# Last two token tiles with row and slot buffers of their own, the plan split around the last slots, and the first expert tile's rows loaded without the plan

## The chip, the cores and the metric

One core of a Trainium2 chip. The metric is the device time of one execution in microseconds (us), the median of the runs; a profiled execution gives the trace. A core has five engines with programs of their own: TensorE (PE: matmuls and transposes), VectorE (DVE), ScalarE (ACT), GpSimd (POOL) and SyncE (SP, which only issues DMAs here). They wait for each other through semaphores.

## What is computed

Two networks follow each other over T = 2048 tokens of width 256, in float32. The first norms each token, applies gains and shifts picked by ids and by three small condition networks, and runs a two-layer MLP with a layer norm. The second is a mixture of eight experts: each token goes to the two experts with the highest gate.

```
h = _ln(x, pw_g[pathway_ids], pw_b[pathway_ids])
h = _ln(h, cp_g[compartment_ids], cp_b[compartment_ids])
...
cat = jnp.concatenate([w[0] * h, w[1] * t, w[2] * m, w[3] * n, w[4] * r, w[5] * s], axis=-1)
y = _ln(silu(cat @ int_W1 + int_b1) @ int_W2 + int_b2, int_g, int_be)
...
probs = softmax(y @ w_gate.T);  topw, topi = top_k(probs, 2);  topw = topw / sum(topw)
out = sum over the two experts e of  topw_e * ((silu(y @ w1[e].T) * (y @ w3[e].T)) @ w2[e].T)
return x + out
```

## The kernel before

**Token stage.** The 2048 tokens are 16 tiles (`NTOK`) of 128. All engines run `pipeline(engine, step, 0, NTOK + 4, HEAD, TAIL)`: step n works on several tiles at once, each piece with a lag. The first 6 steps and the last 6 (14 to 19) are written out, those between are a hardware loop. The order inside a step is fixed in each engine's `step`, so an engine that waits holds up all that follows it. For tile i the end of the chain is: PE `project` (L1329), DVE `stats_y` (L979 to L986), POOL `root_y` (L546, result `r_y`), DVE `bias_y` (L992, `nm_y`), ACT `norm_y` (L684), PE `flip_y` (L1316), ACT `affine_y` (L671), PE `logits` (L1337), DVE `route` (L1009 to L1028: best two experts, one-hots, running counts `seen`), POOL `exp_gap` (L546, result `q_`), PE `rank` (L1344, L1345), DVE `slots` (L1039 to L1053: the two weights and the two destination rows) and POOL `scatter` (L572: two indirect DMAs that write the tile's 128 rows to `routed_rows` in HBM, once for each chosen expert).

**Row buffers.** What `scatter` sends lies in `y_rows`, two buffers by the tile's parity: the normed row (copied in twice by ACT, `copy_rows`, L691), the token's number (DVE, `number_rows`, L997) and the weight (`slots`, L1043 and L1050). The destination rows lie in `slot`, also two buffers. So `number_rows` and `copy_rows` of tile i first wait until both scatters of tile i - 2 have landed (`s_scat`). In step n, DVE runs `slots` of tile n - 4, then `number_rows` of n - 3, then `stats_y` of n - 2 side by side with `route` of n - 3, then `bias_y` of n - 2, then one `rest_of_unit` (L1060). POOL runs `scatter` of n - 4, `root_y` of n - 2 and `exp_gap` of n - 3, in this order.

**The seam between the stages.** After the last `route`, PE adds up the counts of all experts, and DVE makes the plan: `count_tiles` (before `slots` of the last tile, in step 19) gives the rows at which each expert's region ends (`tail_i`, 2 steps, `TAILS`) and the tiles of each expert (4 steps); after the pipeline 10 more steps give the expert and the first row of each of up to 39 tiles (`tile_exp`, `tile_row`), each step waiting for the one ahead. SP and ACT then write padding behind each expert's rows (`pad_regions`, L401). SP waits for the whole plan, for all scatters and for the padding of region 0, reads `tile_row[0]` into a register and loads the first expert tile's 128 rows into `xs` (`load_xs`, L486 to L492); the second tile's follow. PE waits for the plan and then transposes the first rows (`flip_in`, L1387).

**Expert stage.** 32 to 39 tiles of 128 rows, each with the weights of its expert: PE `gate_up` and `down` (L1378 to L1380, three products each since values are split into a float16 and a bfloat16 part), ACT `silu`, `round_h`, `affine_xs`, `round_xs`, DVE `rest_of_xs` (L1146), `hidden`, `rest_of_h`, `weigh`. The weights are split the same way, in 48 units of 896 columns: ACT rounds a unit (L732), DVE (L1060) or POOL (L614) takes the rest. A unit is rounded in place of one two back, so ACT waits for DVE. Eleven units are done in the token stage, nine at the seam (`units_left`: five on DVE ahead of `rest_of_xs` of tile 0, four after it), and the others beside the first seven expert tiles.

**Memory.** The buffers of both stages share one tensor, `both`. In the token stage its first 512 columns are `x_t` and the next 1024 `pw` (the rows that `gather_pw` fetches, last read by DVE for tile 15 in step 14); in the expert stage columns 0 to 515 are `xs`, and `xf` follows.

## Time and profile before

| | |
|---|---|
| median of 3 runs | 471.83 us (470.83 to 473.33) |
| the profiled execution, as timed | 475.75 us |
| its span in the trace | 473.9 us |
| PE busy | 393.0 us, 83% |
| DVE busy | 275.0 us, 58% |
| ACT busy | 240.2 us, 51% |
| POOL busy | 172.9 us, 36% |
| mean granted TensorE clock | 0.933 |
| first product of the expert stage | starts at 182.06 us |

The profiled execution took 1.85 us more than its span, and 3.9 us more than the median of the runs. Busy shares are means over both stages: PE is nearly full in the expert stage (49 to 50 of each 50 us from 250 to 450 us) and idle in most of the time between 156 and 182 us, the seam. So a wait at the seam has to be read there and not from the shares.

### The profile page before, as it was taken

Reading aid. Unit: us, or ns where it says so; the run is one execution under the profiler, and the core shown is the slowest. Engines: PE = TensorE matmul, PEld = TensorE weight load, DVE = VectorE, ACT = ScalarE, POOL = GpSimd, SP = SyncE. Lnnn points to the kernel's source line nnn. Section 1 sums busy time; section 2 is a strip of 40 time slices with the busy share of each in tenths; the row PEclk is TensorE's granted clock in tenths of the full one; section 3 lists DMA queues with packets and bytes.
Section 4 is the critical chain, followed back from the end, with each engine's and each line's share of the span. In section 5 each row is a group of like instructions: output and inputs, shape, how many; then the busy total and the mean of one; then the engine's idle time right before and its main releaser. Section 6 shows DMA issues by size and latency. Waiting matters only on the chain.

```text
span 473.9 us, 10753 instructions
## 1 busy us (share of the span) xinstructions
PE 393.0 (83%) x2531; PEld 272.2 (57%) x2532; DVE 275.0 (58%) x898; ACT 240.2 (51%) x494; POOL 172.9 (36%) x176
## 2 busy tenths in 40 slices
PE   4547988999999306887888999999999999999962
PEld 2235777887787202554545666666676666666641
DVE  1547778778876387786874454454454454453520
ACT  2622657667765347766863444444444444343520
POOL 3352367777755421345542112212212212212121
PEclk9768899999999656899999999999999999999986
DMA  7962568789778824345436556556556556557581
GB/s 238 335 229 45 173 217 262 234 284 281 238 249 278 301 100 156 70 83 72 72 63 120 90 97 120 99 85 121 99 86 119 102 90 112 106 85 111 90 99 16
DMA packets 93971, 69.03 MB, mean 146 GB/s; under 512 B 71032, under 2 KB 88457, under 8 KB 93563
## 3 DMA queue, kind: packets, MB, share of 16 engines
q1 hardware_dynamic: 85338, 55.07, 46.2%
q0 software_dynamic: 8032, 13.15, 14.3%
q10 hardware_dynamic: 576, 0.53, 0.3%
q8 instruction: 10, 0.16, 0.2%
q14 instruction: 15, 0.11, 0.1%
HBM read 39.86 MB, written 12.36 MB: 110 GB/s over the span
## 4 chain that ended last, share of the span: by engine, by line
PE 52%; issue 13%; POOL 10%; DVE 9%; DMA 9%; ACT 4%; SPq 2%; POOLq 1%; DVEq 0%; ACTq 0%
PE bank L1378 15%; PE bank L1379 15%; PE bank L1380 15%; POOL routed_rows L572 3%; DMA both<-both 3%; DMA routed_rows<-both,slot 3%; POOL both L541 2%; DMA both<-routed_rows 2%; PE bank L1387 2%; POOL r_y L546 1%; ACT w_all L732 1%; POOL pw_idx L538 1%; DVE both L1146 1%; PE bank L1236 1%; ACT both L768 1%
## 5 line engine op out<-in xcount | busy, mean ns | idle before, releaser
L1378 PE MATMUL bank<-w_all,both 128*128 x576 | 175.3, 311 | 18.4 <-DVE both L1146 7.3
L1379 PE MATMUL bank<-w_all,both 128*128 x576 | 176.8, 310 | 0.0
L1380 PE MATMUL bank<-w_all,both 128*128 x576 | 174.9, 310 | 0.0
L606 POOL DMA_INDIRECT out_rows<-both,tok x36 | 57.7, 1602 | 187.0 <-DVE both L1175 177.5
L1378 PEld LDWEIGHTS bank<-w_all,both 128*128 128x128 f16 x576 | 56.8, 99 | 50.2 <-issue 25.8
L759 ACT CAST both<-both 128x512 f16<-128x512 f32 x72 | 40.7, 565 | 82.1 <-DVE both L1154 64.1
L1159 DVE TENSOR_TENSOR both<-both 128x512 bf16<-128x512 f32 x72 | 49.1, 681 | 49.9 <-ACT both L759 49.9
L1154 DVE TENSOR_TENSOR both<-both,bank 128x512 f32<-128x512 f32 x72 | 44.3, 615 | 55.2 <-PE bank L1380 54.4
L1380 PEld LDWEIGHTS bank<-w_all,both 128*128 128x128 bf16 x576 | 57.1, 99 | 27.1 <-issue 1.5
L1379 PEld LDWEIGHTS bank<-w_all,both 128*128 128x128 f16 x576 | 56.8, 99 | 26.5 <-issue 1.0
L752 ACT ACTIVATE both<-bank 128x512 f32<-128x512 f32 x72 | 38.9, 540 | 45.8 <-PE bank L1380 45.8
L732 ACT CAST w_all<-w_all 128x896 f16<-128x896 f32 (+1 forms) x48 | 44.9, 938 | 8.5 <-DVE w_all L1060 7.1
L1298 PE MATMUL bank<-w_all,both 128*128 128x256 f32 x192 | 47.5, 385 | 0.0
L1060 DVE TENSOR_TENSOR w_all<-w_all 128x896 bf16<-128x896 f32 (+1 forms) x38 | 42.1, 1116 | 2.3 <-ACT w_all L732 1.3
L572 POOL DMA_INDIRECT routed_rows<-both,slot x32 | 31.9, 998 | 18.4 <-DVE slot L1053 10.2
L1298 PEld LDWEIGHTS bank<-w_all,both 128*128 128x128 f32 x192 | 35.5, 191 | 4.2
L614 POOL TENSOR_TENSOR w_all<-w_all 128x896 bf16<-128x896 f32 x10 | 21.2, 2120 | 30.7 <-ACT w_all L732 30.7
L768 ACT ACTIVATE both<-bank,ln_gb 128x128 f32<-128x128 f32 x74 | 29.6, 449 | 1.9 <-PE bank L1387 1.9
L1146 DVE TENSOR_TENSOR both<-both 128x256 bf16<-128x256 f32 x37 | 18.9, 510 | 18.3 <-ACT both L775 18.1
L1387 PE MATMUL bank<-ident,both 128*128 128x128 f32 x74 | 14.9, 284 | 14.2 <-DMA both<-routed_rows 14.2
L1387 PEld LDWEIGHTS bank<-ident,both 128*128 128x128 f32 x74 | 10.3, 145 | 22.7 <-issue 16.4
L1175 DVE TENSOR_SCALAR both<-bank,weight 128x256 f32<-128x256 f32 x36 | 17.2, 478 | 8.8 <-PE bank L1380 8.7
(150 smaller groups left out, 495.8 us busy)
## 6 DMA issues: line engine op xcount, KB each, us to landing
w_all<-in_w_exp SPq DMA_DIRECT2D x16, 1008.0 KB, 5.5
both<-routed_rows SPq DMA_DIRECT2D x38, 129.0 KB, 2.1
w_all<-in_w_exp SPq DMA_DIRECT2D x2, 2048.0 KB, 10.8
both<-in_x_t SPq DMA_DIRECT2D x16, 128.0 KB, 2.3
out_rows<-w_all SPq DMA_DIRECT2D x16, 128.0 KB, 5.1
w_all<-in_x SPq DMA_DIRECT2D x2, 768.0 KB, 12.7
w_all<-in_w_exp SPq DMA_DIRECT2D x1, 1280.0 KB, 6.0
both<-both SPq DMA_TRANSPOSE x72, 3.2
```

The lines of the kernel that those rows point to most:

```text
L572: nc.gpsimd.indirect_dma_start(routed, bass.IndirectOffsetOnAxis(ap=slot[i.parity][:, k:k + 1], axis=0), y_rows[:, i.parity, k, :], None). ...
L606: nc.gpsimd.indirect_dma_start(out, bass.IndirectOffsetOnAxis(ap=tok[t.parity][:, 0:1], axis=0), yo[:, t.parity, :], None, compute_op=ALU. ...
L732: nc.scalar.copy(w_hi[:, bass.ds(u.at(2 * I), I)], w_all[:, bass.ds(u.at(I, SHIFT * I), I)]).then_inc(split_hi, 1)
L752: nc.scalar.activation(sg[h], bank[2 * h][:, 0:n], ACT.Silu).then_inc(sg_done[h], 1)
L759: nc.scalar.copy(hsp[h].bitcast(F16)[:, 0:n], hh[h]).then_inc(hi_done[h], 1)
L1060: nc.vector.tensor_tensor(w_lo[:, bass.ds(u.at(2 * I, I), I)], w_all[:, bass.ds(u.at(I, SHIFT * I), I)], w_hi[:, bass.ds(u.at(2 * I), I)], ...
L1154: nc.vector.tensor_tensor(hh[h], sg[h], bank[2 * h + 1][:, 0:width[h]], ALU.mult).then_inc(h_done[h], 1)
L1159: nc.vector.tensor_tensor(hsp[h].bitcast(BF16)[:, n:2 * n], hh[h], hsp[h].bitcast(F16)[:, 0:n], ALU.subtract).then_inc(lo_done[h], 1)
L1298: last = mm(o, cat[:, p, n, :], w_in[:, c, :], start=False, stop=(n == 5))
L1378: mm(o, x_hi, w(w_hi, 0), start=first, stop=False)
L1379: mm(o, x_hi, w(w_lo, 1), start=False, stop=False)
L1380: return mm(o, x_lo, w(w_hi, 0), start=False, stop=last)
```

## The change

Five edits at the seam; line numbers behind it are 16 to 18 higher.

- Tiles 14 and 15 take their rows from `last_rows`, laid over `pw` and the first 8 columns behind it, and their destination rows from two small tensors, `last_slot`. So `number_rows` and `copy_rows` no longer wait for scatters for these two tiles.
- In step 17 POOL runs `root_y` of tile 15 before `scatter` of tile 13.
- The plan's third to sixth steps move behind `slots` of the last tile (`count_on`).
- SP loads the first expert tile's rows from row 0 of `routed_rows` without reading the plan; the wait for the plan comes after it, ahead of the second tile's load. The waits for the scatters and for region 0's padding stay.
- PE waits for the plan after the first `flip_in` instead of before it.

```diff
--- before.py
+++ after.py
@@ -220,6 +220,7 @@
         cat = share(2 * 6 * P).rearrange("p (b c t) -> p b c t", b=2, t=P)
         yn = share(2 * D).rearrange("p (b d) -> p b d", b=2)
         y_rows = share(2 * K * ROW).rearrange("p (b k r) -> p b k r", b=2, k=K)
+        last_rows = both[:, 2 * D:2 * D + 2 * K * ROW].rearrange("p (b k r) -> p b k r", b=2, k=K)
         st_a = sb("st_a", [P, 10])
         r_a = sb("r_a", [P, 1])
         st_y = sb("st_y", [P, 10])
@@ -239,6 +240,18 @@
         pos_k = sb("pos_k", [P, K, E])
         slot_f = sb("slot_f", [P, K])
         slot = [sb(f"slot{p}", [P, K], I32) for p in range(2)]
+        last_slot = [sb(f"last_slot{p}", [P, K], I32) for p in range(2)]
+
+        def of_last(i):
+            return isinstance(i.pair, int) and i.at() >= NTOK - 2
+
+        def rows_of(i):
+
+            return last_rows[:, i.parity] if of_last(i) else y_rows[:, i.parity]
+
+        def slot_of(i):
+            return last_slot[i.parity] if of_last(i) else slot[i.parity]
+
 
 
 
@@ -477,7 +490,6 @@
             sp.wait_ge(out_mm, NTOK)
             load_late(1)
             pad_regions(sp, 0, 2)
-            sp.wait_ge(plan_step, PLAN)
             sp.wait_ge(s_spare, 16)
             for p in range(2):
                 sp.wait_ge(s_scat[p], 16 * K * NTOK // 2)
@@ -491,10 +503,11 @@
                     sp.sem_inc(relay_s, 1)
                 sp.dma_start(xs[:, t.parity, :], routed[bass.ds(row, P), :]).then_inc(s_xs[t.parity], 16)
 
-            for n in range(2):
-
-                sp.wait_ge(s_tail[n], 16)
-                load_xs(Tile(0, n))
+            sp.wait_ge(s_tail[0], 16)
+            sp.dma_start(xs[:, 0, :], routed[0:P, :]).then_inc(s_xs[0], 16)
+            sp.wait_ge(s_tail[1], 16)
+            sp.wait_ge(plan_step, PLAN)
+            load_xs(Tile(0, 1))
             load_late(2)
             pad_regions(sp, 4, 6)
             for e in range(2, E):
@@ -570,8 +583,8 @@
                 pool.sem_inc(relay_p, 1)
                 for k in range(K):
                     nc.gpsimd.indirect_dma_start(
-                        routed, bass.IndirectOffsetOnAxis(ap=slot[i.parity][:, k:k + 1], axis=0),
-                        y_rows[:, i.parity, k, :], None).then_inc(s_scat[i.parity], 16)
+                        routed, bass.IndirectOffsetOnAxis(ap=slot_of(i)[:, k:k + 1], axis=0),
+                        rows_of(i)[:, k, :], None).then_inc(s_scat[i.parity], 16)
 
             pool.wait_ge(pro_v, VARX)
             power(rstd_x[:, 0:FIRST], var_x[:, 0:FIRST], minus_half[:, 0:FIRST], pro_p)
@@ -587,7 +600,10 @@
             nc.gpsimd.tensor_tensor(w_x, w_x, w_in[:, 8:10, :], ALU.add).then_inc(pro_p, 1)
 
             def step(n):
-                for lag, work in ((2, gather_pw), (1, root_a), (-4, scatter), (-2, root_y), (-3, exp_gap)):
+                works = (2, gather_pw), (1, root_a), (-4, scatter), (-2, root_y), (-3, exp_gap)
+                if isinstance(n.pair, int) and n.at() == NTOK + 1:
+                    works = (-2, root_y), (-4, scatter), (-3, exp_gap)
+                for lag, work in works:
                     if n.plus(lag).inside(NTOK):
                         work(n.plus(lag))
                 for k, (first, last) in enumerate(GROUPS):
@@ -685,10 +701,10 @@
 
             def copy_rows(i):
                 act.wait_ge(yn_done, i.at(1, 1))
-                if not i.is_first(2):
+                if not i.is_first(2) and not of_last(i):
                     act.wait_ge(s_scat[i.parity], i.pair * (16 * K))
                 for k in range(K):
-                    last = nc.scalar.copy(y_rows[:, i.parity, k, 0:D], yn[:, i.parity, :])
+                    last = nc.scalar.copy(rows_of(i)[:, k, 0:D], yn[:, i.parity, :])
                 last.then_inc(row_step, 1)
 
             norm_x(Tile(0, 0))
@@ -992,9 +1008,9 @@
                 nc.vector.tensor_scalar(nm_y[:], st_y[:, 6:7], -1.0, r_y[:], ALU.mult, ALU.mult).then_inc(nmy_done, 1)
 
             def number_rows(i):
-                if not i.is_first(2):
+                if not i.is_first(2) and not of_last(i):
                     dve.wait_ge(s_scat[i.parity], i.pair * (16 * K))
-                nc.vector.tensor_copy(y_rows[:, i.parity, :, D + 1],
+                nc.vector.tensor_copy(rows_of(i)[:, :, D + 1],
                                       token_id[:, bass.ds(i.at(), 1)].broadcast_to([P, K])).then_inc(id_step, 1)
 
             def route(i):
@@ -1033,24 +1049,24 @@
                     dve.wait_ge(slot_step, i.at(SLOTN, n))
                 def s(ins):
                     ins.then_inc(slot_step, 1)
-                p = i.parity
+                rows = rows_of(i)
                 dve.wait_ge(rank_mm, i.at(1, 1))
                 dve.wait_ge(q_done, i.at(1, 1))
                 s(nc.vector.tensor_scalar(den[:], q_[:], 1.0, None, ALU.add))
                 s(nc.vector.tensor_tensor(pos[:], bank[7][:, 0:E], region_e, ALU.add))
                 yield
                 w(1)
-                s(nc.vector.reciprocal(y_rows[:, p, 0, D:D + 1], den[:]))
+                s(nc.vector.reciprocal(rows[:, 0, D:D + 1], den[:]))
                 w(2)
                 for k in range(K):
                     s(nc.vector.tensor_tensor_reduce(out=pos_k[:, k, :], in0=pos[:], in1=oh[:, k, :], scale=1.0, scalar=0.0,
                                                      op0=ALU.mult, op1=ALU.add, accum_out=slot_f[:, k:k + 1]))
                 yield
                 w(3)
-                s(nc.vector.tensor_tensor(y_rows[:, p, 1, D:D + 1], q_[:], y_rows[:, p, 0, D:D + 1], ALU.mult))
+                s(nc.vector.tensor_tensor(rows[:, 1, D:D + 1], q_[:], rows[:, 0, D:D + 1], ALU.mult))
                 yield
                 w(5)
-                s(nc.vector.tensor_copy(slot[p][:], slot_f[:]))
+                s(nc.vector.tensor_copy(slot_of(i)[:], slot_f[:]))
 
             def rest_of_unit(u):
 
@@ -1098,6 +1114,7 @@
                 plan(nc.vector.tensor_tensor(tail_i[:], cnt[:], region_e[0:1, :], ALU.add))
                 assert planned[0] == TAILS
 
+            def count_on():
                 plan(nc.vector.tensor_scalar(cnt_i[:], cnt[:], float(P - 1), float(P), ALU.add, ALU.max))
                 plan(nc.vector.tensor_scalar(cnt_i[:], cnt_i[:], 7, None, ALU.logical_shift_right))
                 plan(nc.vector.tensor_copy(ntile[:], cnt_i[:]))
@@ -1121,6 +1138,7 @@
 
             pipeline(dve, step, 0, NTOK + 4, HEAD, TAIL)
 
+            count_on()
             ended, tiles = (gate_s[0:1, n * E * NT:(n + 1) * E * NT].rearrange("o (t e) -> o t e", e=E) for n in range(2))
             plan(nc.vector.tensor_tensor(ended, t_num[:, :, None].broadcast_to([1, NT, E]),
                                          t_end[:, None, :].broadcast_to([1, NT, E]), ALU.is_ge))
@@ -1365,8 +1383,6 @@
             mm(bank[5][:, 0:E], ones[:], seen[:, NTOK % 2, :], start=True, stop=True).then_inc(rank_mm, 1)
 
 
-            pe.wait_ge(plan_step, PLAN)
-
             def expert_of(t):
                 return pe.value_load(tile_exp[0:1, bass.ds(t.at(), 1)], min_val=0, max_val=E - 1)
 
@@ -1435,6 +1451,7 @@
                     down(before_t, e_b, 1)
 
             flip_in(Tile(0, 0))
+            pe.wait_ge(plan_step, PLAN)
             pipeline(pe, expert_step, 0, LEAST, 2, 0)
             n = tile_count(pe)
             tiles_needed(pe, n, expert_step)
```

POOL, from `root_y` of step 16 to the last scatter. `r_y` and `q_` are the results of `root_y` and `exp_gap`, and the number of a slot buffer is the tile's parity. Before:

```order
L546 TENSOR_TENSOR r_y<-st_y,minus_half 128x1 [waits ly_step]
L546 TENSOR_TENSOR q_<-euler,gap 128x1 [waits top_step]
L572 DMA routed_rows<-both,slot1 17536x258 [waits id_step,slot_step,row_step]
L572 DMA routed_rows<-both,slot1 17536x258
L546 TENSOR_TENSOR r_y<-st_y,minus_half 128x1 [waits ly_step]
L546 TENSOR_TENSOR q_<-euler,gap 128x1 [waits top_step]
L572 DMA routed_rows<-both,slot0 17536x258 [waits id_step,slot_step,row_step]
L572 DMA routed_rows<-both,slot0 17536x258
L546 TENSOR_TENSOR q_<-euler,gap 128x1 [waits top_step]
```

The same stretch in the change:

```order
L559 TENSOR_TENSOR r_y<-st_y,minus_half 128x1 [waits ly_step]
L559 TENSOR_TENSOR q_<-euler,gap 128x1 [waits top_step]
L559 TENSOR_TENSOR r_y<-st_y,minus_half 128x1 [waits ly_step]
L585 DMA routed_rows<-both,slot1 17536x258 [waits id_step,slot_step,row_step]
L585 DMA routed_rows<-both,slot1 17536x258
L559 TENSOR_TENSOR q_<-euler,gap 128x1 [waits top_step]
L585 DMA routed_rows<-both,last_slot0 17536x258 [waits id_step,slot_step,row_step]
L585 DMA routed_rows<-both,last_slot0 17536x258
L559 TENSOR_TENSOR q_<-euler,gap 128x1 [waits top_step]
```

`root_y` of tile 15 now stands ahead of the two scatters of tile 13; `exp_gap` of tile 14 still stands behind them.

DVE, step 19, from the last `route` to the plan's later part. Before:

```order
L1028 TENSOR_TENSOR seen<-seen,oh_sum 128x8 [waits rank_mm,top_step]
L1060 TENSOR_TENSOR w_all<-w_all 128x896 [waits split_hi]
L1097 COPY cnt<-bank5 1x8 [waits rank_mm]
L1098 TENSOR_TENSOR tail_i<-cnt,small 1x8 [waits plan_step]
L1101 TENSOR_SCALAR cnt_i<-cnt 1x8 [waits plan_step]
L1102 TENSOR_SCALAR cnt_i<-cnt_i 1x8 [waits plan_step]
L1103 CAST ntile<-cnt_i 1x8 [waits plan_step]
L1104 SCALAR_TENSOR_TENSOR t_end<-ones,ntile 1x8 [waits plan_step]
L1039 TENSOR_SCALAR den<-q_ 128x1 [waits q_done,rank_mm,plan_step]
```

In the change:

```order
L1044 TENSOR_TENSOR seen<-seen,oh_sum 128x8 [waits rank_mm,top_step]
L1076 TENSOR_TENSOR w_all<-w_all 128x896 [waits split_hi]
L1113 COPY cnt<-bank5 1x8 [waits rank_mm]
L1114 TENSOR_TENSOR tail_i<-cnt,small 1x8 [waits plan_step]
L1055 TENSOR_SCALAR den<-q_ 128x1 [waits q_done,rank_mm,plan_step]
```

The four steps now follow the last tile's `slots`, ahead of the plan's ten others.

SP, the loads of the first two expert tiles' rows. Before:

```order
L486 TENSOR_LOAD tile_row [waits s_scat1,s_scat0,s_tail0,s_spare,plan_step]
L486 ISA x2
L492 ISA
L492 DMA both<-routed_rows 128x258
L486 TENSOR_LOAD tile_row [waits s_tail1]
```

In the change:

```order
L507 DMA both<-routed_rows 128x258 [waits s_scat1,s_tail0,s_scat0,s_spare]
L498 TENSOR_LOAD tile_row [waits plan_step,s_tail1]
L498 ISA x2
L504 ISA
L504 DMA both<-routed_rows 128x258
```

The register read ahead of the first load is gone, and the wait for the plan stands at the second tile.

## Rows read from the trace of the kernel before

**Rows 1.** The page: the span, and the granted clock in 40 slices of 11.85 us.
```profile
span 473.9 us, 10753 instructions
...
PEclk9768899999999656899999999999999999999986
```

**Rows 2.** Waits between 140 and 185 us: engine, line, releaser; us, times, longest.
```profile
DVE both L997 <- DMA routed_rows<-both,slot: 8.3, 3, 4.4
...
SPq L483 <- DMA routed_rows<-both,slot: 5.0, 1, 5.0
```

**Rows 3.** The chain of waits that ended last, at the seam: start, us, what.
```profile
156.74 9.33 DMA routed_rows<-both,slot
...
172.59 3.79 DMA routed_rows<-both,slot
...
177.25 2.02 DMA both<-routed_rows
```

**Rows 4.** Timeline, step 16: start us, us, engine, line, operation [idle before <- releaser].
```profile
151.32 0.17 DVE L1009 MAX8 top<-bank 128x8 f32<-128x8 f32 x1 [0.77 <-PE bank L1337]
...
152.09 0.57 POOL L546 TENSOR_TENSOR r_y<-st_y,minus_half 128x1 f32<-128x1 f32 x1 [0.70 <-DVE st_y L986]
...
152.70 0.21 DVE L992 TENSOR_SCALAR nm_y<-st_y,r_y 128x1 f32<-128x1 f32 x1
```

**Rows 5.** Timeline, step 17 and the logits of tile 15.
```profile
154.38 0.17 DVE L1053 CAST slot<-slot_f 128x2 int32<-128x2 f32 x1
...
155.36 0.52 PE L1337 MATMUL bank<-wgate,w_all 128*128 128x8 f32 x4
155.40 1.03 POOL L572 DMA_INDIRECT routed_rows<-both,slot  x1 [2.08 <-DVE slot L1053]
...
158.95 0.17 DVE L997 COPY both<-small 128x2 f32<-128x2 f32 x1 [4.40 <-DMA routed_rows<-both,slot]
...
160.86 0.21 DVE L992 TENSOR_SCALAR nm_y<-st_y,r_y 128x1 f32<-128x1 f32 x1
...
163.31 1.02 PE L1337 MATMUL bank<-wgate,w_all 128*128 128x8 f32 x4 [0.90 <-ACT w_all L671]
```

**Rows 6.** Timeline, route of tile 15 to the end of the plan.
```profile
166.23 0.17 DVE L1009 MAX8 top<-bank 128x8 f32<-128x8 f32 x1
...
167.51 1.08 DVE L1060 TENSOR_TENSOR w_all<-w_all 128x896 bf16<-128x896 f32 x1
...
167.68 1.35 POOL L546 TENSOR_TENSOR q_<-euler,gap 128x1 f32<-128x1 f32 x1 [1.81 <-DVE seen L1028]
...
168.51 0.15 DVE L1097 COPY cnt<-bank 1x8 f32<-1x8 f32 x1
...
169.67 0.15 DVE L1039 TENSOR_SCALAR den<-q_ 128x1 f32<-128x1 f32 x1
...
171.25 1.03 POOL L572 DMA_INDIRECT routed_rows<-both,slot  x1 [2.23 <-DVE slot L1053]
...
173.56 0.14 DVE L1136 CAST n_tiles<-t_end 1x1 int32<-1x1 f32 x1
173.90 5.44 DVE L1060 TENSOR_TENSOR w_all<-w_all 128x896 bf16<-128x896 f32 x5 [0.19 <-DVE n_tiles L1136]
```

**Rows 7.** Timeline, the padding that ACT issues, and DVE's first work on expert rows.
```profile
169.84 3.58 ACTq L401 DMA_DIRECT2D routed_rows<-pad_rows  x4
...
181.38 0.43 DVE L1146 TENSOR_TENSOR both<-both 128x256 bf16<-128x256 f32 x1 [2.04 <-ACT both L775]
```

**Rows 8.** Groups of the page: busy us, mean ns of one, idle before.
```profile
L1159 DVE TENSOR_TENSOR both<-both 128x512 bf16<-128x512 f32 x72 | 49.1, 681 | 49.9 <-ACT both L759 49.9
```

**Rows 9.** Timeline, one instruction of that group, beside a POOL subtraction.
```profile
187.78 1.50 DVE L1159 TENSOR_TENSOR both<-both 128x512 bf16<-128x512 f32 x1 [0.68 <-ACT both L759]
```

**Rows 10.** The page's DMA issues: KB of each, median us to landing.
```profile
w_all<-in_w_exp SPq DMA_DIRECT2D x2, 2048.0 KB, 10.8
```

**Rows 11.** One stretch: us, busy of PE, PEld, DVE, ACT, POOL, granted clock, DMA share, GB/s.
```profile
192.00:194.00 2.00, 2.00 (x7) 0.72 (x5) 1.42 (x2) 1.69 (x3) 1.74 (x1) 0.52 0.26 77
```

## The prediction, made before the changed kernel ran

> **What bounds the kernel now.** I read the page first. Its clock line, slices of 11.85 us, shows TensorE granted its full 2.4 GHz up to about 154 us, its low level of 1.2 GHz through most of 154 to 190 us, and the full one again for nearly all the rest [rows 1]. That dip is the seam between the two stages: PE does almost nothing from 156 to 182 us. The expert stage behind it starts when its first rows have come and follows its own pace, so time taken out of the seam comes off the total unless something gives it back.
>
> The list of waits around the seam names two on the scatters [rows 2]: DVE's `number_rows` (8.3 us in 3 waits, the longest 4.4; ACT's `copy_rows` waits beside it) and SP ahead of the first expert rows (5.0 us). The chain of waits says which of them end last: 9.33 us for a scatter of tile 13, issued at 156.74 us, and 3.79 us for the last scatter, then the load of 2.02 us [rows 3]. The timeline places them. In step 17 DVE waits 4.40 us for the scatters of tile 12, until 158.95 us, only to write token numbers into their buffer; `stats_y` of tile 15 and `route` of tile 14 stand behind that wait, though PE had finished tile 14's logits at 155.36 + 0.52 = 155.88 us [rows 5]. In step 18 it waits for tile 13's scatter, 156.74 + 9.33 = 166.07 us, and `route` of tile 15 begins at 166.23 us, though its logits were there at 163.31 + 1.02 = 164.33 us [rows 5, 6]. All that follows hangs on it: the last scatter, the padding, the plan and the first rows.
>
> **The buffers, step 17.** Without the wait DVE is held by PE instead. In step 16, where no scatter is late, MAX starts 0.15 us behind its logits, at 151.32 us; `root_y` starts 0.77 us after MAX and takes 0.57 us, and `nm_y` starts 1.38 us after MAX [rows 4]. From 155.88 us this gives MAX 156.03, `root_y` 156.80 to 157.37, and `nm_y` at 157.41 where it was at 160.86 us [rows 5]: 3.45 us earlier. The path from there to tile 15's logits is unchanged and on PE still at the low clock, 163.31 + 1.02 - 160.86 = 3.47 us, so they end at 160.88 instead of 164.33 us.
>
> **POOL's order.** `root_y` of tile 15 runs ahead of tile 13's scatters; otherwise it would stand behind them. The two took 155.40 to 157.70 us (1.03 us each way, 0.3 between; the second starts at 156.74 us by the chain) [rows 3, 5]. In the new order they run from about 157.55 to 159.85 us, and `exp_gap` of tile 14 from 159.87 to 160.42 us. Its `slots` starts 0.1 us later, and from there to the scatter's issue takes what it did for tile 15, 171.25 - 169.67 = 1.58 us [rows 6]. So tile 14's scatters run from 162.10 to 164.40 us and `exp_gap` of tile 15 from 164.43 to 164.98 us. In the old order `root_y` would end near 158.3 and `exp_gap` of tile 14 near 158.9 us: the logits of tile 15 come 0.9 us later, its `slots` 1.5 us earlier, and the last scatter at about the same time. I cost this edit at nothing, between 0.4 us either way.
>
> **Step 18 and the split plan.** DVE ends `slots` of tile 14 at 161.25 us and starts `route` of tile 15 at 161.40 us, 4.83 us earlier than 166.23. The unit (1.08 us) and the count follow with the same spacing, so `cnt` starts at 168.51 - 4.83 = 163.68 and `tail_i` ends at 164.01 us [rows 6]. Now POOL is what is late: `slots` of tile 15 needs `q_` from 164.98 us and starts at 165.08 instead of 169.67 us. The four plan steps that were moved took about 0.8 us between `tail_i` and 169.67 us. Left in place they would end at 164.8 us, before `q_`: their move is worth nothing here, though it would have given 0.6 us before, where `q_` ended at 167.68 + 1.35 = 169.03 us. They go behind `slots`, so the plan ends at 165.81 + 0.8 + 3.4 = 170.0 us, 3.7 us earlier than 173.70.
>
> **The first rows.** The last tile's scatters are issued 1.58 us after 165.08 us: 166.66 and 168.00 us, before 171.25 and 172.59 us. Landed takes another 3.79 us [rows 3]: 171.8 us. The plan is done by then and no longer asked; the register read goes too, so the load is issued at about 171.95 us instead of 177.25 us [rows 3], 5.3 us earlier, of which 4.6 us are the buffers and 0.7 us the read. PE's wait for the plan, moved behind `flip_in`, costs and gives nothing: the plan is 4 us ahead of the rows. ACT's padding (3.58 us [rows 7]) moves with `tail_i` and a rounding that waits for the same unit, so it stays as far ahead of the load as it was.
>
> **What is late next.** DVE subtracts five units ahead of expert work, 5.44 us [rows 6], now 170.2 to 175.6 us. The expert rows reach it at 181.38 - 5.3 = 176.1 us [rows 7]. That cover is thin, 0.5 us: any further gain before it would be lost to the units, and so the gain is bounded near 5.8 us. Behind it all engines keep their order and their counts; the stage shifts as a whole.
>
> **Sum.** 475.75 - 5.2 = 470.5 us for the execution that was profiled. It stood 3.9 us above the median, so against 471.83 us I forecast **466.6 us**, a gain of 1.1%. A measurement of this kernel can tell about 0.5%, 2.4 us, from no change.
>
> **A port shared by DVE and POOL.** `q_` of tile 15 took 1.35 us where such an operation takes 0.57 us; DVE's L1060 ran beside it [rows 4, 6]. DVE's L1159 took 1.50 us beside a POOL subtraction, mean 0.68 us [rows 8, 9]. In the new order the scatters of tiles 13 and 14 (157.55 and 162.10 us) run beside an L1060 (about 157.8 and 162.7 us); before, none stood there, and all 22 records of L572 in the trace last 0.96 to 1.03 us. If POOL is held until such an L1060 is over, each adds up to 1.1 us on POOL's path: a gain of 3.1 us, 468.7 us. For: both cases above are delays of that kind. Against: a scatter's instruction reads little of the tensor itself. The Trainium skill (SBUF — State Buffer, "SBUF: two separate sides") calls the port pair an exclusive lock and says that descriptors made on GpSimd can't be written while VectorE holds it; by that rule the time would be the 468.7 us of this rival.
>
> **Rival: the last scatter inherits the slow landing.** The scatter of tile 13 took 9.33 us to land beside a 2 MB weight transfer (L465, which goes out when tile 15's out projection is done, ahead of 156 us, and lands after 10.8 us [rows 10]); the last took 3.79 us with it gone [rows 3]. The transfer doesn't move, the scatters come 4.6 us nearer to it. At 9.33 us from 168.0 us the load goes out at 177.4 us: 472 us, no change. Against: it is over near 166.5 us, and the last scatter starts after that. Anything between is possible.
>
> **Rival: slower, by the clock.** In the first expert tiles, where PE has its work, it was granted the low level once more after a pause (0.52 of full in 192 to 194 us [rows 11]). Each us at that level costs half a us there. If the new phase of waits leads to a longer low stretch, it decides from some 15 us on (5.2 gained, 7.6 lost): with 18 us, two tiles and a half, the time is 475.6 us. For: the level followed a pause of PE both times. Against: the pattern of pauses behind the first rows is unchanged, so I expect the same dip, shifted.
>
> **That it doesn't do what it says** would be so if another wait ended last in steps 17 and 18. I have followed those that I found (PE's logits, POOL); the units that DVE owes are one more, and where they bind, the gain is the plan's 3.7 to 4 us, 468.0 us.
>
> **How the numbers follow.** The forecast as worked out: 0.62. The port: 0.16. The units: 0.05. The slow landing: 0.13. The clock: 0.04. The first three are faster than 469.47 us, so faster 0.83, same 0.13, slower 0.04. For the range I take the first three with a median's own uncertainty of some 1.2 us and the bound of 5.8 us below, 466.0 - 1.2 = 464.8 us; above, 468.7 + 1.2 = 469.9, and the nearer part of the slow landings, up to 470.6 us.
>
> **What would show it.** L1013 (before L997) no longer waits; MAX for tile 14 starts near 156.0 and for tile 15 near 161.4 us; L585's last two start near 166.7 and 168.0 us and land within 4 us; SP's first load (L507) near 172 us; DVE's L1164 near 176 us right behind the five units; first product near 176.8 us; the clock's second dip as short as before. A load that goes out later than 174 us, L585 longer than 1.1 us, or a low clock beyond the third expert tile would make it wrong.

## The result, and the profile after

| | before | changed |
|---|---|---|
| median of 20 runs | 473.15 us (470.07 to 476.05) | 470.36 us (467.13 to 474.96) |
| ratio, 95% interval | | 0.9949 (0.9926 to 0.9971) |
| the profiled execution, as timed | 475.75 us | 467.13 us |
| its span | 473.9 us | 465.3 us |
| mean granted TensorE clock | 0.933 | 0.946 |

The change is faster by 0.5%, 2.4 us; I had forecast 1.1%, 5.2 us. Two more sets of the same kernel later gave 0.9967 (0.9937 to 0.9997) and 0.9963 (0.9938 to 0.9989). By the medians the time came out 3.8 us above the 466.6 us that I forecast: 1.3 us because the kernel before had a median of 473.15 us here instead of 471.83 us, the rest because the gain is smaller. The waits that the buffers were to remove went as forecast; about half of the gain did not come.

The page of the changed kernel, first lines and the clock, against [rows 1]:

```profile
span 465.3 us, 10711 instructions
...
PEclk9669999999999657999999999999999999999996
```

The two profiled executions differ by 8.6 us, far more than the medians. So the spans may not be compared as they stand. I cut each in three: the **start**, to the end of tile 14's logits on PE; the **seam**, from there to the issue of the first expert load; the **rest**. The end of the start waits for nothing that was changed.

| profile | start | seam | rest |
|---|---|---|---|
| before, three profiles | 155.88, 155.60, 153.68 | 21.37, 21.03, 20.70 | 296.65, 296.57, 294.82 |
| changed, three profiles | 152.80, 153.79, 152.18 | 17.78, 17.16, 17.25 | 294.72, 294.95, 295.27 |

The seam is what the change works on: 21.03 us on average before, 17.40 us after, 3.6 us shorter. The waits on it, list of the changed kernel from 140 to 180 us, against [rows 2]:

```profile
PE bank L1355 <- DVE last_slot L1069: 3.4, 1, 3.4
...
DVE den L1055 <- POOL q_ L559: 3.2, 2, 2.9
...
DVE both L1013 <- DMA routed_rows<-both,slot: 0.7, 1, 0.7
```

DVE's waits for scatters fell from 8.3 to 0.7 us; the 0.7 us are at tile 13, which the change leaves alone. In their place stand two that I had no row for: DVE waits 2.9 us for `q_` of tile 14, and PE, ahead of tile 15's logits, waits 3.4 us for DVE's `slots` of tile 14. The timeline of the changed kernel from step 17 to the first expert rows, which answers to [rows 5 to 7]:

```profile
152.29 0.51 PE L1355 MATMUL bank<-wgate,w_all 128*128 128x8 f32 x4
...
152.96 0.17 DVE L1025 MAX8 top<-bank 128x8 f32<-128x8 f32 x1
...
153.78 0.54 POOL L559 TENSOR_TENSOR r_y<-st_y,minus_half 128x1 f32<-128x1 f32 x1 [3.55 <-DVE st_y L1002]
...
154.36 0.21 DVE L1008 TENSOR_SCALAR nm_y<-st_y,r_y 128x1 f32<-128x1 f32 x1
...
154.49 1.08 DVE L1076 TENSOR_TENSOR w_all<-w_all 128x896 bf16<-128x896 f32 x1
...
154.63 1.84 POOL L585 DMA_INDIRECT routed_rows<-both,slot  x1 [0.31 <-issue]
...
157.77 0.57 POOL L559 TENSOR_TENSOR q_<-euler,gap 128x1 f32<-128x1 f32 x1
158.45 0.15 DVE L1055 TENSOR_SCALAR den<-q_ 128x1 f32<-128x1 f32 x1 [2.88 <-POOL q_ L559]
...
159.32 0.99 PE L1355 MATMUL bank<-wgate,w_all 128*128 128x8 f32 x4 [3.41 <-DVE last_slot L1069]
...
160.47 0.17 DVE L1025 MAX8 top<-bank 128x8 f32<-128x8 f32 x1 [1.23 <-PE bank L1355]
...
161.37 0.97 POOL L585 DMA_INDIRECT routed_rows<-both,last_slot  x1 [0.30 <-issue]
...
161.76 1.08 DVE L1076 TENSOR_TENSOR w_all<-w_all 128x896 bf16<-128x896 f32 x1
...
162.35 0.92 POOL L559 TENSOR_TENSOR q_<-euler,gap 128x1 f32<-128x1 f32 x1
...
163.41 0.15 DVE L1055 TENSOR_SCALAR den<-q_ 128x1 f32<-128x1 f32 x1 [0.31 <-POOL q_ L559]
...
164.99 1.21 POOL L585 DMA_INDIRECT routed_rows<-both,last_slot  x1 [1.72 <-DVE last_slot L1069]
...
168.44 5.44 DVE L1076 TENSOR_TENSOR w_all<-w_all 128x896 bf16<-128x896 f32 x5 [0.19 <-DVE n_tiles L1154]
...
170.58 0.34 SPq L507 DMA_DIRECT2D both<-routed_rows  x1
...
174.68 0.42 DVE L1164 TENSOR_TENSOR both<-both 128x256 bf16<-128x256 f32 x1 [0.80 <-ACT both L791]
```

And the chain of waits, against [rows 3]:

```profile
166.50 3.93 DMA routed_rows<-both,last_slot
170.58 2.05 DMA both<-routed_rows
```

Tile 14's logits end at 152.80 us here. From that point:

| us after tile 14's logits | before | forecast | changed |
|---|---|---|---|
| `r_y` of tile 15 starts | 4.38 | 0.92 | 0.98 |
| tile 13's two scatters end | 1.82 | 3.97 | 4.94 |
| `q_` of tile 14 starts | 5.06 | 3.99 | 4.97 |
| `route` of tile 15 (MAX) | 10.35 | 5.52 | 7.67 |
| `slots` of tile 15 | 13.79 | 9.20 | 10.61 |
| last scatter issued | 16.71 | 12.12 | 13.70 |
| first expert load | 21.37 | 16.07 | 17.78 |

The first row is right to 0.1 us. One us is lost in tile 13's scatters, the first of which took 1.84 instead of 1.03 us, and another on the way to tile 15's `route`. I took this to the chip.

### The profile page after: what moved, and what is told of

The parts are those of the page before. It is cut to its first block, busy times and chain, and to the rows that moved or that the text cites. A ratio compares the mean times of both kernels' runs of the same rounds, so it can differ in the third digit from the quotient of the medians.

```text
span 465.3 us, 10711 instructions
## 1 busy us (share of the span) xinstructions
PE 387.5 (83%) x2496; PEld 270.0 (58%) x2532; DVE 275.7 (59%) x898; ACT 240.5 (52%) x494; POOL 173.9 (37%) x176
## 3 DMA queue, kind: packets, MB, share of 16 engines
HBM read 39.86 MB, written 12.36 MB: 112 GB/s over the span
## 4 chain that ended last, share of the span: by engine, by line
PE 51%; issue 13%; POOL 12%; DVE 10%; DMA 8%; ACT 4%; POOLq 1%; SPq 1%; DVEq 0%; ACTq 0%
PE bank L1396 15%; PE bank L1394 15%; PE bank L1395 13%; DMA both<-both 4%; POOL routed_rows L585 4%; POOL both L554 2%; PE bank L1403 2%; POOL r_y L559 2%; POOL q_ L559 2%; DMA both<-routed_rows 1%; DVE both L1164 1%; POOL pw_idx L551 1%; DVE both L1177 1%; PE bank L1262 1%; ACT w_all L748 1%
## 5 line engine op out<-in xcount | busy, mean ns | idle before, releaser
L1394 PE MATMUL bank<-w_all,both 128*128 x576 | 174.4, 309 | 17.3 <-DVE both L1164 9.0
L1396 PE MATMUL bank<-w_all,both 128*128 x576 | 174.1, 308 | 2.0 <-issue 0.2
L1395 PE MATMUL bank<-w_all,both 128*128 x541 | 162.5, 304 | 0.0
L1177 DVE TENSOR_TENSOR both<-both 128x512 bf16<-128x512 f32 x72 | 50.2, 697 | 49.5 <-ACT both L775 49.5
L585 POOL DMA_INDIRECT routed_rows<-both,slot x28 | 28.8, 1028 | 11.6 <-issue 7.8
L1164 DVE TENSOR_TENSOR both<-both 128x256 bf16<-128x256 f32 x37 | 18.9, 510 | 17.1 <-ACT both L791 17.0
L554 POOL DMA_INDIRECT both<-in_pw_tab,pw_idx x16 | 16.9, 1054 | 13.7 <-POOL pw_idx L551 13.7
```

What stands on the lines that cost most here:

```text
L585: nc.gpsimd.indirect_dma_start(routed, bass.IndirectOffsetOnAxis(ap=slot_of(i)[:, k:k + 1], axis=0), rows_of(i)[:, k, :], None).then_inc(s ...
L1177: nc.vector.tensor_tensor(hsp[h].bitcast(BF16)[:, n:2 * n], hh[h], hsp[h].bitcast(F16)[:, 0:n], ALU.subtract).then_inc(lo_done[h], 1)
L1394: mm(o, x_hi, w(w_hi, 0), start=first, stop=False)
L1395: mm(o, x_hi, w(w_lo, 1), start=False, stop=False)
L1396: return mm(o, x_lo, w(w_hi, 0), start=False, stop=last)
```

## Experiments

In all that follows the seam and its points are counted from the end of tile 14's logits, so that the start's spread does not enter. "Last scatter" is the issue of the second one of tile 15; from it to the load it took 3.0 to 4.7 us in these profiles, with the chance of the landing in it, so the last scatter is the sharper measure.

### The change again

> The changed kernel once more. I call the time from the end of tile 14's logits on PE to the issue of the first expert load the seam: 21.37 us before, 17.78 us in the first profile of the change, where I had forecast 16.07. Theory A (the seam sets the gain, and it is worth 3.6 us): the seam is 17.8 us again within 0.3, and the ratio to the kernel before is near 0.992. Theory B (part of the seam's gain is given back in the expert stage): the seam repeats, but the ratio is 0.995 or more and the stretch from the first load to the end is about 1 us longer than in the kernel before (296.65 us).

Ratio 0.9967 (0.9937 to 0.9997). All points of POOL and DVE fall within 0.02 us of the first profile (last scatter 13.70), the seam was 17.16 us, the rest 294.95 us. The ratio says B, the trace does not: the rest is no longer than before's. From the first load to DVE's first work on tile 33 (L1146, L1164) it took 254.35, 254.03 and 253.74 us in three profiles of before and 253.77, 253.69 and 254.50 us in three of the change. Nothing is given back there. In this execution the chain of waits at the seam does not go through the landing: it goes from `slots` of tile 15 through the plan to DVE's five units, which end 21.08 us after the logits, and the first expert rows are taken up at 21.24 us. The two paths lie that close together in the change.

### Before again

> The kernel before, unchanged, a second profile. From the logits of tile 14 to tile 33 of the expert stage it took 275.7 us in the first profile, and the change 271.6 and 270.9 us, 4 to 5 us less, while the timed ratios (0.9949 and 0.9967) say 2.4 and 1.6 us. Theory A (the first profile of before caught long scatter landings, 9.3 us for tile 13, and the usual wait is shorter): the waits of number_rows sum to 2 us less here, seam near 19.5 us. Rival (the seam of before is the same each time and only the first 50 us of the kernel vary): seam 21.4 us within 0.3 again.

> The kernel before, unchanged, a third profile, same expectations as for the second: theory A a seam near 19.5 us, rival 21.4 us within 0.3. The spread of the three tells how much of the change's gain depends on the execution.

Seams of 21.03 and 20.70 us; DVE waited 4.11 and 3.61 us, then 4.11 and 2.92 us for the scatters of tiles 12 and 13, where the first profile had 4.40 and 3.38 us. A is out, and the rival's 21.4 us within 0.3 is missed too: the seam varies by 0.7 us, and the first profile was 0.34 us above the mean. That much of my sum was luck of the profile that I read.

### One part at a time: the buffers, and POOL's order

The buffers alone:

> The change's row and slot buffers alone: POOL's order, the undivided plan and the first load with the plan as before. Theory A, by the rows of both profiles: nothing of the scatters is beside a unit's subtraction, PE's logits of tile 15 come after slots of tile 14 anyway; last scatter issued 12.5 us after tile 14's logits, seam 17.2 us, so the buffers give more alone (4.2 us) than all five edits together (3.6 us). Rival (all edits add up): seam 18.5 us or more, 0.7 us for the register read and more for the order.

```diff
-                works = (2, gather_pw), (1, root_a), (-4, scatter), (-2, root_y), (-3, exp_gap)
-                if isinstance(n.pair, int) and n.at() == NTOK + 1:
-                    works = (-2, root_y), (-4, scatter), (-3, exp_gap)
-                for lag, work in works:
+                for lag, work in ((2, gather_pw), (1, root_a), (-4, scatter), (-2, root_y), (-3, exp_gap)):
...
-            count_on()
...
-            sp.wait_ge(s_tail[0], 16)
-            sp.dma_start(xs[:, 0, :], routed[0:P, :]).then_inc(s_xs[0], 16)
...
+            for n in range(2):
+                sp.wait_ge(s_tail[n], 16)
+                load_xs(Tile(0, n))
```

Last scatter 12.51 us, seam 16.90 us, ratio 0.9934 (0.9905 to 0.9963): shorter than the change's seam. The buffers give 4.1 us alone, and the four other edits together take 0.5 us back (at the last scatter 1.2 us, of which the direct first load returns 0.7). The rival falls. The two ratios by themselves (0.9934 here, 0.9967 for the change in the same set) are too close to tell the kernels apart.

Only POOL's order put back:

> The change with POOL's old order in step 17 (scatter of tile 13 ahead of root_y of tile 15). Theory A (the new order puts two scatters beside DVE's subtractions and delays q of tile 14): seam 16.1 us, 1.7 us shorter than the change; tile 13's scatters 1.03 us each. Rival (the order is worth what it was made for, 0.9 us on the logits of tile 15): seam 18.5 us.

```diff
-                if isinstance(n.pair, int) and n.at() == NTOK + 1:
-                    works = (-2, root_y), (-4, scatter), (-3, exp_gap)
```

Last scatter 12.18 us, seam 16.01 us, ratio 0.9911 (0.9875 to 0.9947). A second set confirmed it:

> The change with POOL's old order, a second time. It is the fastest so far (ratio 0.9911, seam 16.01 us). Theory A (the seam sets it): seam 16.0 us within 0.3 and a ratio near 0.990, 1.5 us faster than the change. Rival (the first ratio was luck): a ratio of 0.995 or more.

Seam 15.62 us, a little below what A allowed, ratio 0.9922 (0.9891 to 0.9953). POOL's and DVE's stretch in the first of the two profiles:

```profile
152.37 1.03 POOL L585 DMA_INDIRECT routed_rows<-both,slot  x1 [2.15 <-DVE slot L1066]
...
153.71 0.96 POOL L585 DMA_INDIRECT routed_rows<-both,slot  x1 [0.31 <-issue]
...
154.69 0.57 POOL L559 TENSOR_TENSOR r_y<-st_y,minus_half 128x1 f32<-128x1 f32 x1
155.25 0.54 POOL L559 TENSOR_TENSOR q_<-euler,gap 128x1 f32<-128x1 f32 x1
155.30 0.21 DVE L1005 TENSOR_SCALAR nm_y<-st_y,r_y 128x1 f32<-128x1 f32 x1 [0.85 <-POOL r_y L559]
155.43 1.08 DVE L1073 TENSOR_TENSOR w_all<-w_all 128x896 bf16<-128x896 f32 x1
...
157.75 1.02 PE L1352 MATMUL bank<-wgate,w_all 128*128 128x8 f32 x4 [0.90 <-ACT w_all L684]
...
160.39 1.34 POOL L559 TENSOR_TENSOR q_<-euler,gap 128x1 f32<-128x1 f32 x1
```

Tile 13's scatters run while DVE has no subtraction, 1.03 and 0.96 us, and both small operations follow at once. `r_y` of tile 15 comes 0.9 us later than in the change, but `q_` of tile 14 2.5 us earlier, and `route` of tile 15 starts at 6.15 instead of 7.67 us. So the new order costs 1.5 us at the last scatter. With the old order tile 15's logits end 157.75 + 1.02 - 155.30 = 3.47 us after `nm_y` starts, as in the kernel before, and PE's wait ahead of them is on ACT (L684) and not on `slots` of tile 14.

### The wait for PSUM bank 7

PE's `logits` and `rank` both write bank 7, and `logits` of tile 15 waits until `slots` of tile 14 has read its ranks there.

> The change, with the logits of tile 15 in PSUM bank 0 instead of bank 7, so that they no longer wait until slots of tile 14 has read bank 7. Theory A (that wait held PE in the change, 1.2 us on route of tile 15, but POOL's scatter of tile 14 hides most of it): route of tile 15 starts 6.4 us after tile 14's logits instead of 7.67, q of tile 15 ends 0.3 us earlier, seam 17.4 us. Rival (the bank is the whole miss): seam 16.4 us.

```diff
-                if not i.is_first():
+                if not i.is_first() and not final(i):
                     pe.wait_ge(slot_step, i.at(SLOTN))
                 for f in range(DC):
-                    last = mm(bank[7][:, 0:E], y_t[:, f, :], wgate[:, f, :], start=(f == 0), stop=(f == DC - 1))
+                    last = mm(logit_bank(i), y_t[:, f, :], wgate[:, f, :], start=(f == 0), stop=(f == DC - 1))
```

```profile
159.53 1.03 POOL L591 DMA_INDIRECT routed_rows<-both,last_slot  x1 [1.69 <-DVE last_slot L1075]
...
159.93 1.08 DVE L1082 TENSOR_TENSOR w_all<-w_all 128x896 bf16<-128x896 f32 x1
...
161.87 0.57 POOL L565 TENSOR_TENSOR q_<-euler,gap 128x1 f32<-128x1 f32 x1
```

MAX of tile 15 starts at 6.34 instead of 7.67 us, as A had it, but the last scatter goes out at 13.36, only 0.34 us earlier: POOL is busy with tile 14's scatters until 9.53 us anyway, and what is won is that `q_` no longer runs beside the subtraction (0.57 instead of 0.92 us). The seam of 16.52 us looks like the rival's 16.4, but that is luck: the landing was short, 3.0 us. The bank wait is real and by itself worth a third of a us. This and the other runs with one profile each are read by such points, which in the change's three profiles agree within 0.02 us.

### POOL beside a DVE subtraction

> The change, with DVE's subtractions of the units in steps 17 and 18 (two of 38) replaced by a product of the same length with one input in SBUF instead of two, so these two units' low halves are not computed. Theory A (POOL is held by a DVE operation that reads two tensors in SBUF through the port they share): tile 13's first scatter takes 1.03 us instead of 1.84, q of tile 15 near 0.57 instead of 0.92 us, seam 0.8 to 1.2 us shorter than the change's 17.2 to 17.8. Rival (any DVE operation beside it holds it, or the 1.84 us come from something else in the new order): 1.84 us again and the same seam.

```diff
+                if other:
+                    nc.vector.tensor_scalar(w_lo[:, bass.ds(u.at(2 * I, I), I)], w_all[:, bass.ds(u.at(I, SHIFT * I), I)],
+                                            0.0, None, ALU.mult).then_inc(split_lo, 1)
+                    return
```

```profile
154.46 0.62 DVE L1077 TENSOR_SCALAR w_all<-w_all 128x896 bf16<-128x896 f32 x1
...
154.60 1.38 POOL L585 DMA_INDIRECT routed_rows<-both,slot  x1 [0.31 <-issue]
...
160.87 1.13 POOL L585 DMA_INDIRECT routed_rows<-both,last_slot  x1 [0.30 <-issue]
```

Neither expectation held. The replacement was not of the same length, it took 0.62 us, and it still held the scatter up, to 1.38 us. Laid side by side, a scatter that starts inside a DVE operation is longer than 1.03 us by nearly the part it overlaps: 0.94 us of overlap gave 0.81 us (the change, tile 13), 0.48 us gave 0.35 us (here). Tile 14's second scatter, which had started 0.39 us ahead of such a product, took 1.13 instead of 0.97 us. Last scatter 13.05 us, 0.65 us earlier than in the change, so at least that much of the price comes from POOL beside DVE's operations. The Trainium skill (SBUF — State Buffer, "Who interferes with whom") names both kinds: an operation with two inputs in SBUF, against a GpSimd instruction that reads SBUF, and one like `tensor_scalar` in a mode that uses both ports. It infers that an operation with two inputs leaves the making of descriptors alone; the trace agrees with the first and not with this, since the subtraction held the scatter to 1.84 us. Read with this inference, the page does not give the 468.7 us that the prediction took from it.

### A third order for POOL

> The change with tile 13's scatter in step 17 behind both small POOL operations (root_y of tile 15, exp_gap of tile 14, then the scatter). Theory A (POOL's queue is what is late in steps 17 and 18: q of tile 14 stands behind 3 us of scatters, and PE's logits of tile 15 wait for slots of tile 14): slots of tile 14 starts right behind DVE's unit, seam near 15 us, total 2.5 to 3 us faster than the change. Rival (the scatters themselves are the chain, so moving one back only delays the last): seam 17.8 us or more.

```diff
-                    works = (-2, root_y), (-4, scatter), (-3, exp_gap)
+                    works = (-2, root_y), (-3, exp_gap), (-4, scatter)
```

```profile
154.31 1.50 POOL L559 TENSOR_TENSOR q_<-euler,gap 128x1 f32<-128x1 f32 x1
...
154.33 1.08 DVE L1076 TENSOR_TENSOR w_all<-w_all 128x896 bf16<-128x896 f32 x1
...
166.94 5.44 DVE L1076 TENSOR_TENSOR w_all<-w_all 128x896 bf16<-128x896 f32 x5 [0.19 <-DVE n_tiles L1154]
...
172.43 0.42 DVE L1164 TENSOR_TENSOR both<-both 128x256 bf16<-128x256 f32 x1
```

Seam 15.31 us, as A expected, but ratio 0.9940 (0.9907 to 0.9974), which can't be told from the change's nor from the old order's, and is not the 2.5 to 3 us that A gave. `q_` of tile 14 now meets the subtraction itself (1.50 us) and tile 13's scatters push tile 14's back, so the last scatter is at 12.36 us, 0.2 us later than with the old order; the short seam comes from a landing of 2.8 us. And DVE's five units end at 166.94 + 5.44 = 172.38 us, so the first expert rows are taken up at 172.43 us, 4.48 us behind the load where it is 4.0 to 4.3 us else: here the units hold the rows, and a sooner load gains nothing.

The prediction set this bound at a fixed time. It moves: the units follow the plan, and the plan follows `slots` of tile 15. Where the plan is divided the units end 10.5 us after these `slots` start (10.61 and 21.08 us in the change, 9.08 and 19.56 in the old order, 9.26 and 19.73 here). What brings `slots` forward brings the units forward with it; only what is gained behind them, in the landing or the load, is cut off.

### The plan and the first load

> The change with the plan's four steps back ahead of slots of tile 15. Theory A (q of tile 15 ends 0.3 us behind tail_i, so only 0.3 us of the four steps' 0.8 is hidden): slots of tile 15 starts 11.15 us after tile 14's logits instead of 10.61, seam 0.5 us longer, 18.0 us. Rival (as I forecast: worth nothing, q is later than the plan): seam unchanged, 17.5 us.

```diff
-            def count_on():
...
-            count_on()
```

`slots` of tile 15 starts at 11.11 us, 0.5 us later, as A said; but the last scatter goes out at 14.03 us, only 0.33 us later, since it no longer runs beside a plan step with two inputs (1.03 us instead of 1.21 us). So the divided plan is worth 0.33 us at the last scatter in the change. It costs nearly as much at the units, since its four steps now stand behind `slots`: they end at 21.08 us in the change and at 20.77 us here. The seam, 17.60 us with a landing of 3.4, can't tell the two. With POOL's old order:

> The change with both POOL's old order and the undivided plan: what is left of it are the buffers and the first load without the plan. In the old order q of tile 15 ends at 8.9 us and slots starts at 9.08 us after tile 14's logits. Theory A: the four plan steps end at 9.6 us, slots of tile 15 starts 0.5 us later than with the divided plan, seam 16.2 to 16.4 us, ratio near 0.992. Rival (the divided plan is worth nothing): seam 15.8 us.

Last scatter 12.51 against 12.18 and 12.11 us, seam 16.67 us, ratio 0.9906 (0.9872 to 0.9941). Again 0.3 us, and in the time not to be told from the divided plan.

> The change with the wait for the plan and the register read back ahead of the first load, and PE's wait ahead of the first transposes. Theory A (the plan, done 15.5 us after tile 14's logits, is ahead of the landing, only the read shows): 0.6 to 0.7 us between landing and load, seam 18.1 us. Rival (the plan is the later one): seam 18.5 us or more.

```diff
+            sp.wait_ge(plan_step, PLAN)
             sp.wait_ge(s_spare, 16)
...
-            sp.dma_start(xs[:, 0, :], routed[0:P, :]).then_inc(s_xs[0], 16)
+            for n in range(2):
+                sp.wait_ge(s_tail[n], 16)
+                load_xs(Tile(0, n))
```

The chain of that kernel:

```profile
168.45 3.00 DMA routed_rows<-both,last_slot
172.33 1.96 DMA both<-routed_rows
```

Landed at 171.45, loaded at 172.33 us: 0.88 us, where the change takes 170.58 - 166.50 - 3.93 = 0.15 us. The register read is worth 0.7 us; the plan itself was never late. The seam of 17.57 us hides that behind a landing of 3.0 us.

### Without the buffers

> The change without its buffers: tiles 14 and 15 use the old rows and slots and wait for the scatters again; POOL's new order, the divided plan and the direct first load stay. Theory A (POOL's root_y of tile 15 now stands ahead of tile 13's scatter and waits behind DVE's wait for tile 12's scatter): tile 13's scatter goes out some 5 us later, tile 15 waits for it, seam 3 us or more longer than before, 0.7 to 1.2 us taken off for the read and the plan; slower than before by about 0.5%. Rival (the four small edits are harmless without the buffers): seam 20.1 us, faster by 0.2%.

```diff
-            return isinstance(i.pair, int) and i.at() >= NTOK - 2
+            return False
```

```profile
154.85 0.17 DVE L1013 COPY both<-small 128x2 f32<-128x2 f32 x1 [4.12 <-DMA routed_rows<-both,slot]
...
157.01 1.84 POOL L585 DMA_INDIRECT routed_rows<-both,slot  x1 [0.31 <-issue]
159.15 0.96 POOL L585 DMA_INDIRECT routed_rows<-both,slot  x1 [0.30 <-issue]
...
161.89 0.17 DVE L1013 COPY both<-small 128x2 f32<-128x2 f32 x1 [0.34 <-DMA routed_rows<-both,slot]
```

Tile 13's scatters did go out later, at 5.00 and 7.14 us instead of -0.48 and 0.86, but the second landed at 9.9 us, when that of before had landed too (166.07 - 155.88 = 10.2 us); the first landed at 9.3 us instead of 8.1. In the kernel before the second took 9.33 us and landed within 0.2 us of the 2 MB transfer beside it (10.35 us); here it took 2.7 us and landed 1.0 us behind that transfer (8.90 us). So by these landings a scatter that starts early waits for the transfer and one that starts late does not; no run without the transfer tests it. My 3 us were wrong: the seam is 20.41 us. The ratio of 1.0070 (1.0043 to 1.0098) I could not explain with it.

PE's wait for `slots` of tile 14 is there in this kernel too: 3.41 us, and tile 15's logits end 5.95 us after `nm_y`, as in the change. So it comes with POOL's new order and not with the buffers.

> The change without its buffers, a second set. Its first profile had a seam of 20.41 us, 0.6 us shorter than before, but the timed ratio was 1.007, 3.3 us slower. Theory A (the seam of this kernel varies with the landing of tile 13's scatter, which goes out 4 to 6 us later here, and the first profile caught a short one): seam 23 us or more this time. Rival (the time is lost elsewhere, in the start or the end): seam 20.4 us again, ratio 1.007 again, start or end longer than before's. Luck: seam 20.4 us and a ratio near 0.999.

Seam 20.37 us again, ratio 1.0022 (0.9997 to 1.0047). Part of the first ratio was luck; that this kernel is no faster than before in spite of its seam, 0.6 us shorter, holds. Its two profiles show where the time goes, and it is the rival's place, the end: the rest took 297.71 and 297.88 us, against 294.82 to 296.65 us in the three of before, all of it behind tile 33 (43.8 and 44.3 us against 41.1 to 42.5 us). The mean granted clock of its timed executions was lower as well, 0.937 and 0.936 against 0.939 to 0.940 for the kernel before. Whether the edits bring this on or two executions happened on it stays open.

### What moves single executions

> The changed kernel, a third set. Its seam is 3.5 us shorter than before's mean (17.16 to 17.78 against 20.70 to 21.37 us), the two timed ratios so far give 2.4 and 1.6 us. Theory A (a lottery outside the seam, the TensorE clock's low stretches in the first 55 us and behind the last tile, moves single executions by up to 4 us and the sets by about 1 us): a seam of 17.2 to 17.8 us, ratio between 0.990 and 0.997, and the profile's time explained by seam, start and end. Rival (something outside the seam is slower in the change each time): start or end longer than in each profile of before.

Seam 17.25 us, ratio 0.9963. The granted clock between 45 and 50 us, in the first profile of before and the third of the change:

```profile
45.00:50.00 5.00, 2.50 (x17) 1.85 (x16) 4.67 (x19) 3.49 (x7) 2.75 (x4) 0.87 0.69 215
```
```profile
45.00:50.00 5.00, 4.30 (x28) 3.67 (x29) 4.43 (x18) 4.54 (x8) 1.61 (x2) 1.00 0.69 266
```

All seventeen profiles have the same program in their first 140 us, and their start ended between 152.0 and 156.4 us. The longest two, 155.9 and 156.4 us, had a clock of 0.87 and 0.90 in this stretch and 0.79 and 0.75 in the 5 us behind it; those with 1.00 in both ended the start between 152.0 and 152.9 us. The stretch from tile 33 to the end took 39.8 to 44.3 us, with a low clock in its last part (0.67 from 460 to 470 us in the first profile of before). The spread of the start can't come from the change. For the end this is not shown: within one kernel it was at most 1.4 us (41.1 to 42.5 us in three of before, 40.8 to 41.2 us in three of the change, 41.1 and 42.3 us in two of the old order), less than between kernels. Start and rest make up 5.0 of the 8.6 us between the first two profiles: 3.1 us in the start, 1.9 us in the rest, and 3.6 us in the seam. What they do not explain is that the three timed ratios of the change (2.4, 1.6 and 1.7 us) stay below its seam's 3.6 us, while its profiled executions (467.13, 467.69 and 466.51 us) all lie below the medians of their sets. Timed executions carry no trace, but each has its mean granted clock. It was 0.940 to 0.941 over the change's three sets, where its three profiled executions had 0.946, 0.943 and 0.945; the kernel before had 0.939 over the sets run beside the second and the third, and 0.933, 0.933 and 0.939 in its profiles. So the profiles show the change in better executions than its sets have, and the kernel before twice in worse ones. That widens the difference of the spans. In the one profile of before at 0.939 the seam was 20.70 us, and against that one its gain is 3.3 us. Where the rest of the 1.2 to 2 us is stays open.

## Why the prediction was half right

- **What bounds the kernel, and the waits to be removed.** Right in the main. The seam was the place, `number_rows` the wait that ended last twice, and the buffers carry the whole gain (4.1 us alone). The clock line was misread: it is not full up to about 154 us but shows 0.6 to 0.8 in its second to fifth slice, where, between 45 and 55 us, the executions differ.
- **The buffers, step 17.** Right to 0.1 us: MAX, `r_y` and `nm_y` of tile 15 at 0.16, 0.98 and 1.56 us after the logits (forecast 0.15, 0.92 and 1.53).
- **"POOL's order: I cost this edit at nothing, between 0.4 us either way."** Wrong, and the step that failed: it cost 1.5 us (12.18 against 13.70 us at the last scatter). The forecast had put both orders at 12.12 us; the old order came to 12.18 us, and its seam to 16.01 and 15.62 us where I had 16.07. I had worked out both orders, but without POOL being held beside DVE (0.81 us on tile 13's scatter) and without bank 7, which turns a late `q_` of tile 14 into a late `route` of tile 15.
- **From there to tile 15's logits, "the path is unchanged", 3.47 us.** Wrong for the new order, and part of the same failure. It took 160.31 - 154.36 = 5.95 us, because `logits` waits for `slots` of the tile before it, over bank 7. In the trace of before that wait had been met 0.6 us earlier and left no row; it stands in the code. It is POOL's new order that makes it bind: with the old order the path took 3.47 us, and without the buffers 5.95 us. My own numbers held the conflict: tile 15's logits were to start at 160.88 - 1.02 = 159.86 us, and `slots` of tile 14 to end at 161.25 us. By itself the wait cost 0.34 us at the last scatter (bank run), since POOL stood beside it.
- **The rival with the port.** Its mechanism happened, at tile 13's scatter and at `q_` of tile 15 (0.92 us), not at tile 14's scatters: those had started before the subtraction and kept 1.03 and 0.97 us, and the subtraction its 1.08 us. Its 3.1 us of gain were the nearer figure, in part by luck: one of its two delays came, and the bank, which it did not have, made up for the other. (The trace of before has 32 records of L572, not 22; their bounds are as given.) I should have seen that the new order, not the buffers, moves tile 13's scatter there.
- **The divided plan, "worth nothing here".** Nearly: 0.33 us at the last scatter, and 0.31 us lost at the units.
- **The first load, 0.7 us.** Right: 0.88 against 0.15 us from landing to load.
- **The landing, 3.79 us.** Right within its spread: it took 2.8 to 4.0 us in the seventeen profiles, 3.93, 3.31 and 3.40 us in those of the change. The slow landing of the rival did not happen.
- **The units as the bound.** Right that they are next, wrong that they stand still: they follow `slots` of tile 15 by 10.5 us. In the change the rows came 0.8, 0.2 and 0.3 us behind them.
- **The slower rival, by the clock.** Did not happen: in the changed kernel's three profiles the second dip is gone (clock 1.00 from 181 to 205 us), as it is in the third of before.
- **The sum.** 5.3 us became 3.6 us in the profiles. At the last scatter 1.58 us are missing: 1.41 us ahead of `slots` of tile 15, from POOL's order with the port and bank 7, and 0.17 us from a scatter beside a plan step (1.21 us). The first profile of before lay 0.3 us above its mean, the landing came 0.2 us sooner. The timed gain of 2.4 us has a further part that stays open. The time, 470.36 us, is at the upper edge of the range, 1.3 us of it because the kernel before had the higher median.

The version to keep is the change with POOL's old order: 0.9911 (0.9875 to 0.9947) and 0.9922 (0.9891 to 0.9953), about 2 us faster than the change by their ratios, 1.5 us by the last scatter.

## What to carry to other kernels

When an order is changed or a long wait removed, list every wait in the code of the instructions behind it, not only those that the trace shows: those met in time before leave no row, and one of them can be next. Check the forecast's own times against that list. Moving an operation ahead of a longer one on a slow queue helps only if what now stands behind it is not needed sooner; write both orders out with all who wait on each. Where executions spread by more than the gain, cut the trace at a point that the change does not touch and compare from there.

## What the hardware showed that I had not expected

- A scatter on POOL that starts inside a DVE operation on SBUF is longer by nearly the overlap (1.84 and 1.38 us instead of 1.03 us), beside a subtraction of 1.08 us and also beside a one-input product of 0.62 us. A scatter that had started first kept its 0.97 us, and the subtraction that began 0.4 us into it its 1.08 us; beside the product it took 1.13 us. The lock of the Trainium skill (SBUF — State Buffer, "SBUF: two separate sides"), exclusive for the whole instruction of whoever starts first, would have blocked that subtraction; for indirect DMAs the trace does not show that side of it.
- The product of 128x896 float32 to bfloat16 with one input took 0.62 us, the subtraction of the same size with two inputs 1.08 us.
- The second scatter of tile 13, issued 6.3 us later beside the same 2 MB transfer, took 2.7 instead of 9.33 us and landed 0.3 us earlier; the first, issued 5.5 us later, landed 1.2 us later.
- The start of the same program took 152.0 to 156.4 us: 152.0 to 152.9 us in the nine profiles with a granted clock of 1.00 between 45 and 55 us, and 153.5 to 156.4 us in the eight with less in the first half of this stretch or in both.
